# The short tile's sum in five parts, and gathered steps in smaller batches, in a three-layer graph convolution

**Trace summary.** How to read it: one execution, slowest core, us unless ns; L and a number is a source line. 1 busy time by engine, 2 the same in 40 slices (tenths; PEclk the granted TensorE clock), 3 DMA queues, 4 the chain that set the end, 5 groups by cost and what they waited for, 6 DMA issues and landing times.

```text
span 1263.1 us, 19518 instructions
## 1 busy us (share of the span) xinstructions
PE 1231.0 (97%) x7413; PEld 603.7 (48%) x7413; DVE 630.9 (50%) x1552; ACT 397.0 (31%) x916; POOL 849.4 (67%) x937
## 2 busy tenths in 40 slices
PE   4899999999999999999999999999999999999997
PEld 3655554444444444444544454444444544454443
DVE  7876663434555555333443345555433433344555
ACT  6776774422333332111221112222111111112222
POOL 7677775777377755776577657772777477747773
PEclk8999999999999999999999999999999999999999
DMA  5343443544255643444354435553444344435553
GB/s 175 108 126 108 121 122 101 154 134 131 77 141 156 147 121 101 130 132 123 107 151 135 120 99 145 148 154 85 131 127 130 94 131 127 131 90 148 154 162 90
DMA packets 110070, 160.05 MB, mean 127 GB/s; under 512 B 43719, under 2 KB 82225, under 8 KB 109970
## 3 DMA queue, kind: packets, MB, share of 16 engines
q0 software_dynamic: 40480, 110.54, 31.8%
q1 hardware_dynamic: 69416, 48.13, 12.8%
q10 hardware_dynamic: 74, 0.05, 0.0%
HBM read 120.51 MB, written 32.10 MB: 121 GB/s over the span
## 4 chain that ended last, share of the span: by engine, by line
PE 92%; DVE 3%; POOL 3%; issue 1%; DMA 1%; ACT 1%; POOLq 0%; DVEq 0%; ACTq 0%
PE pb L1405 68%; PE pb L1266 7%; PE pb L1319 4%; PE pb L1268 3%; PE pb L1285 2%; PE pb L1161 2%; PE pb L1410 1%; POOL GB L942 1%; PE pb L1291 1%; PE pb L1383 1%; DMA gT<-in_table,idx 0%; POOL t L910 0%; DMA GB<-vh,KS 0%; DVE V L1744 0%; PE pb L1194 0%
## 5 line engine op out<-in xcount | busy, mean ns | idle before, releaser
L942 POOL DMA_INDIRECT GB<-vh,KS x837 | 807.8, 965 | 381.7 <-issue 248.0
L1405 PE MATMUL pb<-V,A 128*128 128x512 f16 x4104 | 945.2, 379 | 0.0
L1405 PEld LDWEIGHTS pb<-V,A 128*128 128x128 fp8e4 x4104 | 394.8, 98 | 431.1 <-issue 8.3
L1789 DVE SCALAR_TENSOR_TENSOR pb<-pb,cst,t 128x256 f32<-128x256 f32 (+1 forms) x200 | 97.6, 488 | 364.5 <-ACT t L1120 364.5
L1120 ACT ACTIVATE t<-pb,cst 128x256 f32<-128x256 f32 (+1 forms) x224 | 105.6, 471 | 433.0 <-PE pb L1410 399.6
L1266 PE MATMUL pb<-Whl,gT 128*128 128x512 f16 x384 | 134.7, 381 | 2.0 <-DVE gT L1730 1.4
L1761 DVE SCALAR_TENSOR_TENSOR V<-V,pb 128x256 f16<-128x256 f16 (+1 forms) x200 | 83.7, 420 | 82.5 <-ACT V L1090 82.3
L1090 ACT ACTIVATE V<-pb 128x256 f16<-128x256 f32 (+1 forms) x200 | 76.3, 384 | 139.7 <-DVE pb L1789 139.7
L1268 PE MATMUL pb<-Whl,gT 128*128 128x256 f16 x384 | 104.7, 273 | 0.0
L1632 DVE TENSOR_REDUCE stat<-V 128x1 f32<-128x256 f16 x225 | 91.2, 411 | 0.2
L1780 DVE TENSOR_REDUCE ast<-A 128x1 f32<-128x610 uint8 x100 | 77.8, 778 | 0.0
(11 more groups left out here) (227 smaller groups left out, 683.0 us busy)
## 6 DMA issues: line engine op xcount, KB each, us to landing
vh<-V SPq DMA_DIRECT2D x216, 128.0 KB
GB<-vh,KS POOLq DMA_INDIRECT x837, 2.8
xr<-in_x SPq DMA_DIRECT2D x24, 128.0 KB, 3.3
out<-g SPq DMA_DIRECT2D x24, 128.0 KB, 1.9
xr<-in_W SPq DMA_DIRECT2D x22, 128.0 KB, 2.4
V<-in_xt SPq DMA_DIRECT2D x5, 512.0 KB, 5.3
gT<-w SPq DMA_TRANSPOSE x46
V<-in_xt SPq DMA_DIRECT2D x1, 640.0 KB, 3.9
```

The costliest lines, as they stand in the source:

```text
L942: pool.indirect_dma_start(GB[:, slot, :], None, vh[vbuf[(L, k + 1)]][:, :], bass.IndirectOffsetOnAxis(ap=KS[:, p:p + 1], axis=0))\
L1405: mm = pe.matmul(acc[:, :], A8[:, a, t * P:(t + 1) * P], src[:, a, :], start=False, stop=(n == NT - 1), skip_group_check=True)
L1789: dve.scalar_tensor_tensor(hi, hi, cst[0:r, 1, t:t + 1], lt, ALU.mult, ALU.add).then_inc(S["s_d1"], 1)
```

**Starting point.**

| what | value |
|---|---|
| time, median of 3 runs | 1262.1 us |
| profiled execution | 1264.85 us, span 1263.1 us |
| TensorE matmul busy | 1231.0 us, 97% of the span, 7413 matmuls |
| VectorE / ScalarE / GpSimd busy | 630.9 / 397.0 / 849.4 us |
| mean granted TensorE clock | 0.993 of full speed |
| chain that ended last | TensorE 92%, VectorE 3%, GpSimd 3% |
| share of L1405 (dense) and of L1319 (gathered) in that chain | 68% and 4% |
| L1319, x900 | 66.6 us busy, 383 ns each; 0.6 us idle before them, for the fetched rows |
| L1383 and L1385 (short tile), x144 each | 16.9 us busy each, 273 ns each, 0.0 us idle before them |
| L942 (GpSimd's indirect fetches), x837 | 807.8 us busy, 965 ns each |

**Task.**

```python
def _tagconv(x, src, dst, norm, W, b):          # 3 layers of this, relu behind the first two
    out = x @ W[0]
    h = x
    for k in range(1, K + 1):                   # K = 3 hops
        msg = norm[:, None] * h[src]            # 50000 edges, sorted by dst
        h = jax.ops.segment_sum(msg, dst, num_segments=x.shape[0])
        out = out + h @ W[k]
    return out + b
# x: 3125 x 256 float32, W1..W3: 4 x 256 x 256, b1..b3: 256
# result: layernorm(x + gnn(x)), no scale or shift
```

**Patch.** The tables get more entries: the short hops have 19 batches (18 in the last one), the long hops 18, and the first hop 16, most of one or two steps. The short tile's sum is begun behind dense target 14 in bank 6, which the other tiles of such a hop no longer use; five source tiles are added behind each of targets 14, 15, 16 and 17, and the rest behind target 18.

```diff
-FIRST = {3: 2, 5: 5, 6: 7, 8: 10, 9: 15, 11: 17, 12: 20, 14: 22, 15: 25, 16: 27, 18: 30}
-STEPS = {2: 2, 4: 5, 6: 7, 8: 10, 10: 13, 12: 15, 14: 18, 16: 20, 18: 23, 19: 25}
+FIRST = {3: 2, 4: 4, 5: 5, 6: 7, 7: 9, 8: 10, 9: 13, 10: 15, 11: 17, 12: 19, 13: 20, 14: 22, 15: 24, 16: 25, 17: 28, 18: 30}
+STEPS = {1: 1, 2: 2, 3: 3, 4: 5, 5: 6, 6: 7, 7: 9, 8: 10, 9: 11, 10: 13, 11: 14, 12: 15, 13: 17, 14: 18, 15: 19, 16: 20, 17: 22, 18: 23, 19: 25}
...
-LONGER = {2: 5, 4: 8, 5: 10, 7: 13, 8: 15, 10: 18, 12: 20, 14: 23, 15: 25, 17: 28, 18: 30}
-LAST = {2: 2, 4: 5, 6: 7, 8: 10, 10: 13, 12: 15, 14: 18, 16: 20, 17: 22, 18: 25}
+LONGER = {1: 3, 2: 5, 3: 6, 4: 8, 5: 9, 6: 10, 7: 12, 8: 14, 9: 15, 10: 17, 11: 18, 12: 20, 13: 21, 14: 23, 15: 25, 16: 26, 17: 28, 18: 30}
+LAST = {1: 1, 2: 2, 3: 3, 4: 5, 5: 6, 6: 7, 7: 9, 8: 10, 9: 11, 10: 13, 11: 14, 12: 15, 13: 17, 14: 18, 15: 19, 16: 20, 17: 22, 18: 25}
 LAG = 3
+TAILED = {14: 5, 15: 10, 16: 15, 17: 20}
...
                 if L == 0:
-                    if i + 1 < len(dense(L, k)):
+                    if i + 1 < TD:
                         out.append(("S", 0, k, dense(L, k)[i + 1]))
-                    elif k > 0:
+                    elif i + 1 == len(dense(L, k)) and k > 0:
                         out.append(("S", 0, k - 1, DENSE[0]))
...
+                    if i == min(TAILED) - 1 and (L, k) not in LONG:
+                        out.append(("S", 0, k, NT - 1))
...
+            elif k < 3 and t == NT - 1:
+                b = 6
+                free.append(free.pop(free.index(b)))
             else:
-                b = next(i for i in free if not few or i < 5)
+                b = next(i for i in free if (not few or i < 5) and (i < 6 or k == 3 or (L, k) in LONG))
...
+            def tail_blocks(L, k, first, last):
+
+                e = pe_no[(L, k, NT - 1)]
+                acc, src = PB[e], V[vbuf[(L, k + 1)]]
+                if first == 0:
+                    if L == 0:
+                        pe.wait_ge(S["s_pm"], s_no[(L, k, NT - 1)] + 1)
+                    else:
+                        emptied(p_of[user[e]])
+                        tail(L, k, acc)
+                    if (L, k) == (0, 1):
+                        pe.wait_ge(S["s_at"], len(DENSE))
+                for a in range(first, last):
+                    pe.matmul(acc[0:HALF, 0:F], AT[:, a, TC:TC + HALF], src[:, a, 0:F], start=False, stop=False,
+                              skip_group_check=True)
+                    pe.matmul(acc[HALF:P, 0:F], AT[:, a, TC:TC + HALF], src[:, a, F:512], start=False,
+                              stop=(a == NT - 2), skip_group_check=True)
...
-                    for a in range(NT - 1):
-                        for other in within.get(a, ()):
+                    for place in sorted(within):
+                        for other in within[place]:
                             work(other)
...
+                    tail_blocks(L, k, max(TAILED.values()), NT - 1)
...
+                if it[0] == "P" and k < 3 and t in TAILED and (it[1], k) not in LONG:
+                    ends = [0, *TAILED.values()]
+                    at = list(TAILED).index(t)
+                    tail_blocks(it[1], k, ends[at], ends[at + 1])
```

More of the change, by code:

```diff
@@ L1360, in work @@
                     return
-                if L == 0:
+                if L == 0 and (k == 3 or t < NT - 1):
                     pe.wait_ge(S["s_pm"], s_no[(L, k, t)] + 1)
-                elif e in user:
+                elif e in user and (k == 3 or t < NT - 1):
                     emptied(p_of[user[e]])
@@ L1373, in work @@
                 acc = PB[e]
-                if L > 0:
+                if L > 0 and (k == 3 or t < NT - 1):
                     mm = tail(L, k, acc) if t == NT - 1 else project(L, k, t, acc)
@@ L1377, in work @@
                     src = V[vbuf[(L, k + 1)]]
-                    if (L, k) == (0, 1):
-                        pe.wait_ge(S["s_at"], len(DENSE))
-                    for a in range(NT - 1):
-                        for other in within.get(a, ()):
+                    for place in sorted(within):
+                        for other in within[place]:
                             work(other)
[L1383 to L1386, removed]
+                    tail_blocks(L, k, max(TAILED.values()), NT - 1)
                     mm = pe.matmul(acc[0:HALF, 0:F], AT[:, NT - 1, TC:TC + HALF], src[:, NT - 1, 0:F], start=False,
```

**Effect.** The edit cost 3.7% of the run time.

The changed kernel takes 1308.8 us (median of 8, 1307.24 to 1311.3) against 1262.4 us before, a ratio of 1.0366 with a 95% interval of 1.0355 to 1.0378: 46.4 us slower. The sign of the prediction holds; its size does not, and the time lies outside its range.

The account below looks back on a forecast made before the run. TensorE was taken to bound the kernel in all nine hops; 1262.1 + 15.8 (batches) + 2.6 (split sum) + 3 (first fetches) + 1 (end) = 1284.5, lowered to 1282 us, with 1270 to 1290 in 8 of 10 cases.

Parts of the forecast that it names:

- TensorE bounds the kernel, and the chain runs through it without a gap: In all nine hops TensorE, busy for 97% of the span, is the bound; whatever its queue gains moves the end.
- Every batch pays a fixed 0.22 us: Between dense targets, a batch costs about 0.22 us besides its steps; 72 added batches make 15.8 us.
- A single step could be free: Between dense targets, one step's four matmuls fit behind queued dense ones without fixed price: about 1250 us; faster given 0.07.
- The first batch behind target 1 waits: At hop starts, fetched rows come late: 0.3 us in each of six hops, 1.5 in two, say 3 us.
- Each further part of the split sum costs half the fixed price: In six hops the short tile's sum restarts in four more places, 0.1 us each: 2.6 us by 24 places.
- The end may lose 1 us: At the kernel's end, less matmul work covers the epilogue of the last full tiles: 1 us.

**Why the prediction was right in sign and wrong in size.**

The change made the kernel 46.4 us slower, 1262.4 to 1308.8; 1282 with a range of 1270 to 1290 was forecast. A gathered step is four matmuls of 32 columns; steps stand in batches between dense targets of 128 columns. The main cause is the larger number of these batches, each with a fixed price, and the place of the first one of a hop: the new tables alone cost 30.9 us, the split of the short tile's sum alone 10.5, and the two together 5.0 more. By cause:

| cause | forecast us | measured us | from |
|---|---|---|---|
| 72 more batches between dense targets | 15.8 | 15.8 | 0.22 us each: nine cost 2.0 us in hops without a wait |
| first batch behind target 1: fetched rows, lower clock | 3 | 13.4 | entry taken out: 15.2 us, less 1.8 for eight batches |
| next gathered tile waits for its bank, layer 0 | 0 | 4.6, lower clock included | its projection five matmuls later |
| split sum: four parts more, banks, end | 3.6 | 10.5 | the split alone |
| wait for VectorE in the last hop | 0 | 1.7 | the trace of the changed kernel alone |
| sum | 22.4 | 46.0 | 46.4 measured in all |

The sum mixes runs, so its fit is rough: the split was measured with the old tables, the first batch's place and the bank of layer 0 with the split in. With the new tables alone the first batch's place costs 8.7 us by the dense starts of the trace; the rest of its 13.4 are most of the 5.0 us that the two changes cost only together.

- *TensorE bounds the kernel, and the chain runs through it without a gap.* So it does between the dense targets of a hop. At the start of layer 2 the chain before leaves it for ScalarE and VectorE, from 868.4 to 875.0 us; the waits that were missed stand at the starts of hops and where a bank changes hands.
- *Every batch pays a fixed 0.22 us for the change from 128 columns to 32 and back, and the change adds 72.* Right, though read off batches of two and three only. In the changed kernel one, two and three steps cost 0.43, 0.65 and 0.86 us between dense targets. In the other direction, with batches of five steps in the short hops and 25 batches fewer, the kernel took 1259.6 us, 3.1 less than before, with 0.9 us less in each hop that lost four. The Trainium skill, "TensorEngine Tiling (Array Packing)", section "Tiling Modes", says that a change of the tiling mode drains TensorE. By that rule the price goes with the changes and not with the steps, and these runs agree: 128 to 32 to 128 columns costs 0.22 us for any number of steps, and one change more, to 64 columns on the way, another 0.12.
- *A single step could be free, which would end at 1250 us.* No: it costs 0.43 us, twice what the step itself is worth.
- *The first batch behind target 1 waits 0.3 us in six hops and 1.5 us in two, some 3 us in all.* This is the step that failed most: it cost 13.4 us. Without that batch the kernel took 1293.6 us, 15.2 less than the changed one, of which 1.8 are its eight fixed prices. The two hops that want three steps at once lost the most: the dense starts behind targets 1 and 2 lie 6.7 and 4.6 us further apart than before in the traces, 0.2 to 1.7 us in the six others. Three things were left out. The landing: the last fetch of a batch arrives 2.7 us after it began, and the sum only said that it had "yet to land". The source's completion: with the short tile's sum nearly done ahead of target 18, the last three tiles are ready for VectorE within two microseconds, where each takes about 2.3 us, so the hop's first fetch began 6.5 us behind its first dense matmul instead of 5.2. The split alone moves it to 5.4 only; with the smaller batch behind target 18, and the next gathered tile's projection ahead of that target and not behind it, the last dense tile's last matmul starts 2.4 us ahead of the new hop's first, and not 3.5 as with the split alone. Last, the clock: behind a 3 us stretch in which TensorE was busy for only 0.89, it was granted 0.53 of its full clock on average over 7 us, nearly all at the 1.2 GHz level, and 24 dense matmuls took 7.26 us and not 5.18. Such stretches behind waits for fetched rows add up to 10.2 us, none in the kernel before. The Trainium skill, "TensorE: Matmul & The Clock Gate", section "Part 1: The HAM clock gate", has two rates, 1.2 and 2.4 GHz; the trace agrees.
- *Each further part of the split sum costs half the fixed price, 0.1 us, since it stands directly ahead of a batch.* Right where it does, too low on the whole. With the split alone a part with a batch right behind it costs 0.12 us beyond its matmuls, and one with none 0.22. In the changed kernel the parts behind targets 15 and 16 cost 0.12 us too (dense starts 7.04 us apart, 6.38 with the new tables alone, 0.55 of it the part's matmuls), the two others some 0.22: behind target 17 a projection stands between part and batch, and behind 14 the short tile's own projection goes ahead of the part. So four parts cost 0.7 us in a hop, 0.17 each, and with the old tables 0.9. Going from five parts to two in six hops gave back 3.2 us.
- *The end may lose 1 us.* It lost 2.8: with the split alone the last matmul starts 11.3 us from the end of the span, 8.5 before. VectorE has to normalise three tiles there, one after another, and the short tile's sum had covered 3 us of it.
- *Nothing was said of banks.* Two waits were missed. In layer 0, where a gathered tile's projection is issued in the middle of a dense target, the new tables let one gathered tile end and the next begin one target later, with 14 matmuls, 3 us, to empty bank 7; ScalarE and VectorE need longer, as the dense tile is in line too. Issued 19 matmuls in, the waits vanish and the kernel is 4.6 us faster, some 1 us of it by the clock. And with bank 6 kept for the short tile, a projection at the start of layers 1 and 2 finds its bank just finished by VectorE: 3.7 us in two waits, part of the split's 10.5; against it, the first dense target of layers 1 and 2 takes 0.9 us less. That the bank rule, and not the tight end of the hop, causes these two waits was not tried.

The 1.7 us in the last hop behind target 9 come with the tables alone and were read from the trace, not tried. The next gathered tile again starts one target after the last one ended, and VectorE, which has to empty bank 7 first, runs a dozen small operations on `chk` and `t` from 1228.18 to 1231.23:

```profile
1231.48 0.48 DVE L1860 SCALAR_TENSOR_TENSOR g<-pb,cst,t 128x256 f32<-128x256 f32 x1
...
1232.50 0.39 PE L1272 MATMUL pb<-Whl,gT 128*128 128x512 f16 x1 [1.51 <-DVE g L1862]
```

**What to carry to other kernels.**

Small work packed beside dense work is paid by the number of changes of shape, not by its amount: collect it in the largest batches that the buffers and the fetches allow, and read the price as the intercept of two batch sizes. Before a dependent batch is moved ahead, add up the whole way to it, last tile out of VectorE, store, fetches at their pace, landing, and place it behind that sum; a wait of 2 or 3 us on TensorE can cost more again at the lower clock. And where a long matmul stretch at the end of a phase is moved forward, check what it was covering.

**What the runs showed of the hardware.**

A batch of matmuls of 32 columns, four to a step, between matmuls of 128 columns costs 0.22 us plus 0.215 us per step, for one, two, three and five steps alike. A part of 64 columns between matmuls of 128 costs 0.22 us beyond its own matmuls, and 0.12 us where a batch of 32 columns follows at once. GpSimd's indirect fetches go out every 1.25 us (0.95 busy, 0.30 issue), and land 2.8 us behind their issue (median; 2.73 us in the chain read). A stretch of TensorE with 0.89 us busy of 3.00 was followed by nearly 7 us at a granted clock of 0.53, in which dense matmuls started 0.30 us apart on average instead of 0.216. The same wait of 1.86 us at the start of layers 1 and 2 was followed by 3.4 us at the lower level in four of ten places (five traces of kernels with the split sum) and by none in six.
